# Loads of biases, second layer and expert weights placed after the last pair's token-mixing scores, with the order of the work remade

**Profiler page.** The page is one execution under the profiler, slowest core; times in us unless marked ns, Lnnn a source line. Parts: engine busy times, 40 slices in busy tenths (PEclk is TensorE's granted clock), DMA queues, the critical chain, the costliest instruction groups (busy, mean ns, idle before and its releaser), DMA issues.

```text
span 196.1 us, 3466 instructions; the slowest of 8 cores (193.0 to 196.1 us)
## 1 busy us (share of the span) xinstructions
PE 183.3 (93%) x1394; PEld 88.9 (45%) x1394; DVE 105.0 (54%) x187; ACT 114.0 (58%) x168; POOL 43.6 (22%) x52
## 2 busy tenths in 40 slices
PE   7499799979999999999999999999999999999970
PEld 3387477433334343644444535434454653433420
DVE  5633377999652079914791835221573516551292
ACT  3457667437476664387963547953964496583420
POOL 2019975000002000021000006100065460314500
PEclk9979999999999999999999999999999999999996
DMA  6869100000000260044000000800520000010011
GB/s 140 219 145 244 61 0 5 3 3 0 2 5 3 70 142 0 8 105 107 3 0 0 0 7 10 204 0 3 149 65 19 8 5 0 0 26 5 0 26 26
DMA packets 8920, 8.92 MB, mean 45 GB/s; under 512 B 6280, under 2 KB 7240, under 8 KB 8904
## 3 DMA queue, kind: packets, MB, share of 16 engines
q1 hardware_dynamic: 8616, 8.42, 17.9%
q10 hardware_dynamic: 288, 0.28, 0.4%
HBM read 7.99 MB, written 0.57 MB: 44 GB/s over the span
## 4 chain that ended last, share of the span: by engine, by line
PE 81%; DVE 6%; ACT 6%; issue 3%; POOL 1%; ACTq 0%; DVEq 0%; POOLq 0%
PE psum L961 15%; PE psum L1011 14%; PE psum L1023 14%; PE psum L950 13%; PE psum L916 5%; PE psum L1047 3%; DVE mx L754 3%; PE psum L884 3%; PE psum L986 3%; PE psum L972 2%; PE psum L1095 2%; ACT hid L430 2%; PE psum L894 1%; ACT tanh L560 1%; POOL tanh L305 1%
## 5 line engine op out<-in xcount | busy, mean ns | idle before, releaser
L754 DVE TENSOR_REDUCE mx<-psum 128x4 f32<-128x992 f32 x32 | 36.5, 1182 | 7.1 <-PE psum L986 7.1
L446 ACT ACTIVATE prob<-psum 124x992 f32<-124x992 f32 x32 | 30.4, 1000 | 8.4 <-PE psum L961 8.0
L430 ACT ACTIVATE hid<-psum 128x992 f32<-128x992 f32 x32 | 29.6, 1005 | 9.2 <-PE psum L950 9.2
L961 PE MATMUL psum<-g,nst 64*124 64x496 f32 x128 | 30.6, 591 | 0.3 <-DVE band L785 0.3
L950 PE MATMUL psum<-n2st,experts 64*128 64x496 f32 x128 | 29.3, 589 | 0.0
L1011 PE MATMUL psum<-hid,w 128*64 128x496 f32 x128 | 28.6, 585 | 0.1
L1023 PE MATMUL psum<-prob,nn 124*64 124x496 f32 x128 | 28.3, 584 | 0.0
L394 POOL TENSOR_TENSOR tanh<-tanh 124x256 f32<-124x256 f32 x12 | 9.5, 793 | 73.6 <-DVE tanh L730 73.5
L439 ACT ACTIVATE yt<-psum,biases 128x496 f32<-128x496 f32 x16 | 10.8, 674 | 18.7 <-PE psum L1011 18.7
L730 DVE TENSOR_TENSOR tanh<-psum,comb 124x512 f32<-124x512 f32 x16 | 10.9, 688 | 19.7 <-PE psum L916 16.3
L412 POOL TENSOR_TENSOR stat<-stat,root 124x4 f32<-124x4 f32 x8 | 8.9, 1121 | 55.6 <-DVE stat L698 55.3
(11 more groups left out here) (107 smaller groups left out, 199.0 us busy)
## 6 DMA issues: line engine op xcount, KB each, us to landing
rden<-rec_rows SPq DMA_DIRECT2D x16, 248.0 KB, 4.3
experts<-in_experts SPq DMA_DIRECT2D x1, 516.0 KB, 7.5
hid<-in_last SPq DMA_DIRECT2D x1, 516.0 KB, 9.4
xin<-in_x SPq DMA_DIRECT2D x1, 512.0 KB, 10.7
w<-in_W2T SPq DMA_DIRECT2D x1, 512.0 KB, 6.1
out<-xt SPq DMA_DIRECT2D x8, 62.0 KB
const<-in_const SPq DMA_DIRECT2D x1, 420.0 KB, 9.3
prob<-in_maps SPq DMA_DIRECT2D x1, 384.0 KB, 7.2
```

Source lines behind the costliest of these rows:

```text
L430: nc.scalar.activation(hid[:, e, :, :], banks_of(f"l1_{e}", p)[:, :, 0:PAIR], ACT.Relu).then_inc(drained[f"l1_{e}"], 1)
L446: nc.scalar.activation(prob[0:HALF, i, :].rearrange("p (k n) -> p k n", k=2), banks_of(f"s{i}", p)[0:HALF, :, 0:PAIR], ACT.Exp, scale=ATTN ...
L754: V.tensor_reduce(to[:, :, :, b], banks_of(f"mx{i}", p)[:, :, 0:PAIR].rearrange("p r (k s) -> p r k s", k=2), AX.X, ALU.max).then_inc(drai ...
L961: last = mm(banks_of(f"s{i}", p)[0:HALF, par, 0:PAIR], nst[rows, p % 2, b, tt, 0:HALF], g[rows, p % 2, 2 * four:2 * four + 2, b * TOKENS:( ...
```

**Old kernel.**

| | before |
|---|---|
| median of 3 runs (lowest to highest) | 197.25 us (196.26 to 197.81) |
| profiled execution: its own time | 197.9 us |
| its span on the slowest core (core 6) | 196.1 us |
| spans of the 8 cores | 193.0 to 196.1 us |
| TensorE busy | 183.3 us (93%), 1394 matmuls |
| VectorE busy | 105.0 us (54%) |
| ScalarE busy | 114.0 us (58%) |
| GpSimd busy | 43.6 us (22%) |
| chain that ended last | TensorE 81%, VectorE 6%, ScalarE 6%, issue 3% |

**Task.**

```python
# x: (64, 256, 64); C = 64, 8 heads, 8 experts of 256 hidden, 2 chosen per token
key, qry = x_win @ W_key, x_ctr @ W_qry                 # windows of 9 positions, 248 of them
score = tanh(qry[:, :, None] + key + b) @ v             # token-mixing scores
h = einsum('nwsc,nws->nwc', x_win, softmax(score, axis=2))
v = layernorm(h)                                        # attention over the 248 tokens
A = softmax(q(v) @ k(v).T * SCALE)                      # per head
h = h + concat_heads(A @ val(v)) @ Wout + bout
v = layernorm(h)                                        # mixture of experts
comb = softmax of the top 2 of (v @ Wg.T + bg), placed among the 8
h = h + sum_e comb[e] * (relu(v @ W1[e].T + b1[e]) @ W2[e].T + b2[e])
```

**Modification.** The four loads (`biases`, `W2T`, `experts`, `last`) are taken out of SyncE's first list, and stand in two functions that wait until TensorE has written the token-mixing scores (`sc`) of the last pair. SyncE calls them ahead of its first `maxima`. The orders of SyncE, GpSimd, ScalarE, VectorE and TensorE, and the bank table, are all replaced by others; `set_up_experts` stands later in VectorE's. What each step computes is unchanged.

```diff
@@ sync engine
-            late = [(biases[:, :], io["biases"]), (w2[:, :, :], io["W2T"])]
-            for to, of in late:
-                sp.dma_start(to, of).then_inc(late_loaded, 16)
-            assert len(late) == LATE_LOADS
-            sp.dma_start(experts[:, :], io["experts"]).then_inc(experts_loaded, 16)
-            sp.dma_start(last_in, io["last"]).then_inc(experts_loaded, 16)
+            def load_layer2():
+
+                until_filled(sp, "sc", PAIRS - 1)
+                sp.dma_start(biases[:, :], io["biases"]).then_inc(late_loaded, 16)
+                sp.dma_start(w2[:, :, :], io["W2T"]).then_inc(late_loaded, 16)
+
+            def load_experts():
+
+                until_filled(sp, "sc", PAIRS - 1)
+                sp.dma_start(experts[:, :], io["experts"]).then_inc(experts_loaded, 16)
+                sp.dma_start(last_in, io["last"]).then_inc(experts_loaded, 16)
...
-            maxima(0, 1); maxima(0, 0); maxima(1, 1); denominators(0); store_inverses(0); maxima(1, 0)
+            load_layer2(); load_experts(); maxima(0, 0); maxima(0, 1); maxima(1, 1); maxima(1, 0)
+            denominators(0); store_inverses(0); spread_inverses(0, 0); spread_inverses(0, 1); denominators(1)
...
@@ vector engine
-            set_up_experts(); band_weights(1); softmax_shift(2); norm1(0); softmax_norm(2); variance1(1)
-            gram_out(0, 1); norm1(1); band_weights(2); row_max(0, 4); row_max(0, 5); row_max(0, 7)
-            softmax_shift(3); row_max(0, 6); softmax_norm(3); row_max(0, 1); row_max(0, 3); band_weights(3)
-            row_max(0, 0); gram_out(1, 1); row_max(0, 2); row_max(1, 6); row_max(1, 5); row_max(1, 7)
...
+            norm1(0); band_weights(1); softmax_shift(2); gram_out(0, 1); softmax_norm(2); row_max(0, 4)
+            variance1(1); row_max(0, 0); row_max(0, 2); row_max(0, 1); norm1(1); row_max(0, 3); band_weights(2)
+            softmax_shift(3); row_max(0, 5); softmax_norm(3); row_max(0, 7); row_max(0, 6); gram_out(1, 1)
+            set_up_experts(); row_max(1, 0); row_max(1, 1); row_max(1, 6); row_max(1, 7); row_max(1, 4)
...
@@ tensor engine
-            keep_warm(0, 7); keys_queries(0); keep_warm(1, 3); set_up_maps(); keep_warm(2, 1); keys_queries(1)
-            keys_queries(2); window_scores(0); set_up_products(); window_rows(0); keys_queries(3)
-            keep_warm(3, 5); window_weights(0); window_scores(1); window_spread(0); window_rows(1)
-            keep_warm(4, 3); window_sum(0); keep_warm(5, 2); h_rows(0); window_weights(1); window_scores(2)
-            window_spread(1); window_rows(2); keep_warm(6, 3); window_sum(1); keep_warm(7, 1); norm1_cols(0)
-            h_rows(1); window_weights(2); gram(0, 1); gram(0, 0); window_spread(2); row_max(0, 4)
-            window_scores(3); row_max(0, 5); norm1_cols(1); row_max(0, 6); row_max(0, 7); window_sum(2)
-            window_rows(3); gram(1, 1); gram(1, 0); keep_warm(8, 1); row_max(0, 1); maxima(0, 1); row_max(0, 3)
-            window_weights(3); row_max(0, 2); window_spread(3); row_max(0, 0); score(0, 6); score(0, 3)
...
+            keep_warm(0, 7); keys_queries(0); keep_warm(1, 7); set_up_maps(); keys_queries(1); window_scores(0)
+            keys_queries(2); window_rows(0); set_up_products(); keys_queries(3); window_weights(0)
+            keep_warm(2, 2); window_spread(0); window_scores(1); window_sum(0); window_rows(1); keep_warm(3, 1)
+            h_rows(0); keep_warm(4, 6); window_weights(1); window_scores(2); window_spread(1); window_rows(2)
+            norm1_cols(0); window_sum(1); gram(0, 1); gram(0, 0); h_rows(1); row_max(0, 4); window_scores(3)
+            row_max(0, 0); row_max(0, 3); row_max(0, 2); window_weights(2); row_max(0, 1); window_rows(3)
+            window_spread(2); row_max(0, 5); norm1_cols(1); maxima(0, 0); row_max(0, 7); row_max(0, 6)
+            window_sum(2); gram(1, 0); gram(1, 1); window_weights(3); score(0, 4); score(0, 5); score(0, 0)
...
```

More of the change, by code:

```diff
@@ L45 @@
 PE_ORDER = [
[L46 to L49, removed]
[29 rows of a table removed]
+    ("warm", 0, 0), ("kq", 0, 0), ("warm", 1, 2), ("maps", 0, 0), ("kq", 1, 2), ("sc", 0, 3), ("kq", 2, 2),
+    ("scn", 0, 3), ("products", 0, 0), ("kq", 3, 2), ("et", 0, 3), ("warm", 2, 4), ("rp", 0, 0), ("sc", 1, 3),
+    ("agg", 0, 2), ("scn", 1, 3), ("warm", 3, 0), ("hn", 0, 2), ("warm", 4, 0), ("et", 1, 3), ("sc", 2, 0),
[29 rows of a table added]
 ]
@@ L363, in store @@
                     sp.dma_start(out_v[p, half], res[:, p, 2 * half:2 * half + 2, :]).then_inc(out_stored, 16)
-            maxima(0, 1); maxima(0, 0); maxima(1, 1); denominators(0); store_inverses(0); maxima(1, 0)
[L366 to L370, removed]
+            load_layer2(); load_experts(); maxima(0, 0); maxima(0, 1); maxima(1, 1); maxima(1, 0)
+            denominators(0); store_inverses(0); spread_inverses(0, 0); spread_inverses(0, 1); denominators(1)
+            maxima(2, 0); store_inverses(1); spread_inverses(1, 0); spread_inverses(1, 1); maxima(2, 1)
+            maxima(3, 1); maxima(3, 0); denominators(2); store_inverses(2); spread_inverses(2, 0)
+            spread_inverses(2, 1); denominators(3); store_inverses(3); spread_inverses(3, 0); store(0)
+            spread_inverses(3, 1); store(1); store(2); store(3)
             sp.wait_ge(out_stored, 2 * 16 * PAIRS)
@@ L417, in _ @@
             query_plus_key(3, 1); query_plus_key(3, 2); inverse_root(1, 0); inverse_root(2, 0)
-            inverse_root(3, 0); inverse_root(0, 1); expert_sum(0, 0); inverse_root(1, 1); expert_sum(0, 1)
-            expert_sum(0, 2); inverse_root(2, 1); expert_sum(0, 3); expert_sum(1, 0); inverse_root(3, 1)
-            expert_sum(1, 1); expert_sum(1, 2); expert_sum(1, 3); expert_sum(2, 0); expert_sum(2, 1)
+            inverse_root(3, 0); inverse_root(0, 1); inverse_root(1, 1); expert_sum(0, 0); expert_sum(0, 1)
+            inverse_root(2, 1); expert_sum(0, 2); expert_sum(0, 3); expert_sum(1, 0); expert_sum(1, 1)
+            inverse_root(3, 1); expert_sum(1, 2); expert_sum(1, 3); expert_sum(2, 0); expert_sum(2, 1)
             expert_sum(2, 2); expert_sum(2, 3)
@@ L586, in _ @@
             act.wait_ge(tok_loaded, 16)
[L587 to L605, removed]
-            scores_exp(3, 5); scores_exp(3, 4); scores_exp(3, 7); scores_exp(3, 2); norm2_cols(1)
@@ L607, in _ @@
-            scores_exp(3, 0); scores_exp(3, 3); attn_sums(3, 2); attn_sums(3, 3); attn_sums(3, 1)
-            attn_sums(3, 0); relu(1, 3); relu(1, 6); relu(1, 2); relu(1, 7); relu(1, 0); relu(1, 4); relu(1, 5)
-            relu(1, 1); h2_rows(2); squares2(2); gate_exp(1); expert_out(1, 0); expert_out(1, 1)
-            expert_out(1, 2); expert_out(1, 3); norm2_cols(2); squares2(3); h2_rows(3); relu(2, 4); relu(2, 0)
-            relu(2, 7); relu(2, 2); relu(2, 3); relu(2, 6); relu(2, 1); norm2_cols(3); gate_exp(2); relu(2, 5)
@@ L612, in _ @@
-            expert_out(2, 1); expert_out(2, 2); expert_out(2, 0); relu(3, 4); gate_exp(3); relu(3, 1)
-            relu(3, 0); relu(3, 5); relu(3, 3); relu(3, 2); expert_out(2, 3); expert_out(3, 0); expert_out(3, 1)
-            expert_out(3, 2); relu(3, 6); relu(3, 7); expert_out(3, 3)
+            keys_queries(0); window_tanh(0, 0); window_tanh(0, 1); window_tanh(0, 2); set_up_maps()
+            keys_queries(1); score_rows(0); keys_queries(2); window_tanh(1, 0); window_exp(0); window_tanh(1, 1)
@@ new lines, in _ @@
+            set_up_products(); window_weights(0); window_tanh(1, 2); keys_queries(3); window_tanh(2, 0)
+            score_rows(1); window_out(0); window_tanh(2, 1); window_exp(1); squares1(0); window_tanh(2, 2)
+            window_weights(1); window_tanh(3, 0); score_rows(2); norm1_cols(0); window_tanh(3, 1); window_out(1)
+            window_exp(2); window_tanh(3, 2); gram_out(0, 0); squares1(1); score_rows(3); window_weights(2)
+            norm1_cols(1); maxima(0, 0); window_exp(3); window_out(2); gram_out(1, 0); window_weights(3)
@@ new lines, in _ @@
+            scores_exp(0, 4); scores_exp(0, 5); scores_exp(0, 0); maxima(0, 1); attn_sums(0, 2)
+            scores_exp(0, 1); scores_exp(0, 6); scores_exp(0, 3); scores_exp(0, 7); attn_sums(0, 0)
+            scores_exp(0, 2); attn_sums(0, 3); maxima(1, 1); maxima(1, 0); attn_sums(0, 1); squares1(2)
+            scores_exp(1, 2); scores_exp(1, 5); scores_exp(1, 3); norm1_cols(2); scores_exp(1, 6)
+            scores_exp(1, 1); scores_exp(1, 0); scores_exp(1, 4); scores_exp(1, 7); gram_out(2, 0)
@@ new lines, in _ @@
+            attn_sums(1, 0); attn_sums(1, 3); attn_sums(1, 2); attn_sums(1, 1); maxima(2, 0); window_out(3)
+            squares2(0); h2_rows(0); squares1(3); scores_exp(2, 0); scores_exp(2, 1); scores_exp(2, 4)
+            scores_exp(2, 5); attn_sums(2, 0); maxima(2, 1); norm2_cols(0); norm1_cols(3); attn_sums(2, 2)
+            relu(0, 0); gram_out(3, 0); relu(0, 4); relu(0, 7); relu(0, 1); scores_exp(2, 7); relu(0, 6)
```

(105 more changed lines are left out.)

**Predicted.** TensorE, busy 93% of the span, was taken to bound the kernel. From 197.25 us: -0.8 early gain, +1.5 wait for negated maxima, +0.5 VectorE's subtraction, -0.5 fillers gave 197.9 us; range 194.8 to 200.6 us.

**Effect.** New time over old: 1.0113, so slower.

The changed kernel takes 199.44 us (median of 4 runs, 199.24 to 199.65) against 197.39 us before (median of 4): ratio 1.0113, 95% interval 1.0069 to 1.0157. It is slower by about 2 us. This ratio, and those of the experiments, leave out executions that were slow because cores of a die ran at a disturbed clock. The profiled execution took 199.31 us; its spans were 195.5 to 197.5 us (before: 193.0 to 196.1 us).

The account below looks back on a forecast made before the run.

Parts of the forecast that it names:

- the likeliest case: Whole kernel: time within 1% of the kernel before, chance 0.42.
- the one with a third of the chances: Whole kernel: slower by over 1%, chance 0.33.
- the two costs of the late loads: At 34 to 45 us: TensorE waits for negated maxima, 1.5 us likely; VectorE waits at its subtraction, 0.5 us.
- The early gain: Start of kernel: removing the loads gives back a 1.16 us issue gap and 1.22 us of VectorE, counted 0.5 to 1 us.
- The store of the first negated maxima queues behind the loads: Maxima issued at 39.9 us, needed by first scores at 42.39 us: TensorE waits 0 to 3 us, 1.5 likely.
- VectorE meets its subtraction of the loaded `last` array near the landing: At about 44 us, VectorE nearly full but with slack from 50 us on: 0.5 us lost.
- The new order of the rest moves no work on or off TensorE: Rest of kernel: apart from three fewer warming products, same work and same form of tail; 0, give or take 1.5 us.
- the forecast's faster case: New order fills 2.5 us of TensorE idle at 35 to 48 us, shorter tail adds 1 us: 194 us; faster chance 0.25.
- warming products in the stalls: Fillers that the new order puts in the stalls: 0.5 us taken off the sum.

Follow-up runs that it names:

- Two edits on VectorE's order: Changed kernel with idle time filled: residual of pair 2 ahead of pair 1's gate ranks (198.40 us); or residual and three weighings of pair 0 ahead (199.99 us).

**Why the prediction was right about the side and wrong about the cause.**

The prediction was 197.9 us, range 194.8 to 200.6, with within 1% as the likeliest case. The kernel took 199.44 us against 197.39 us before, 1.1% slower: inside the range, and just beyond the 1% that divides the likeliest case from the one with a third of the chances (the interval, 0.7 to 1.6%, holds both). That the forecast of a small loss came true is luck in part: the two costs of the late loads that it added, 1.5 and 0.5 us, did not occur, and the new order, which it put at nothing, cost about 2 us.

The main cause of the outcome is the new order of the work, not the new place of the loads. With the new orders kept and the four loads put back at the start, the kernel took 199.69 us, 1.2% more than the kernel before, just as with the loads late (1.1%). With the old orders kept and only the loads late, it lost 0.4%.

- **The early gain: the loads' absence cannot bring the first steps forward, 0.5 to 1 us.** For the loads the size was about right, in medians of the 8 cores of one execution each: the last pair's token-mixing scores came at 29.3 us with the loads late and at 29.8 us with the loads early, both under the new orders, and at 31.4 us instead of 32.3 us under the old ones. But the new orders alone brought them from 32.3 to 29.8 us, which the prediction did not count.
- **The store of the first negated maxima queues behind the loads: 1.5 us of TensorE waiting.** This did not happen in the changed kernel: with the token-mixing scores 3 us earlier the loads landed at 39.4 us in the slowest core, and the first attention scores, at 41.9 us there, show no wait for a DMA. It is a true mechanism, though: with the old orders and only the loads late, TensorE waited 1.1 to 2.7 us for that store in seven of the 8 cores (1.5 us at the median of all), and its clock dipped to 0.52 on the mean of 5 us in core 2.
- **VectorE meets its subtraction of the loaded `last` array near the landing: 0.5 us.** It came to it at 43.1 us, 3.7 us behind the landing, and did not wait; no cost from it was seen.
- **The new order of the rest moves no work on or off TensorE, so 0, give or take 1.5 us.** This is the step that failed. It compared amounts of work and not who waits for whom. From the last pair's token-mixing scores to the first attention score the stretch went from 7.95 to 11.08 us, and from there to the end from 153.74 to 155.62 us. In the first of these, three reductions of row maxima (1.18 us each) stand in a row on a full VectorE while TensorE has filled its banks: from 30 to 35 us it was busy 2.65 us of 5 where it had been busy 4.88 (core 2). VectorE was full there before too (4.97 of 5 us), with the same three reductions in a row; new is that TensorE got to them 3 us ahead, and the first attention score did not come sooner for it (40.6 us, before 40.2 us). The idle time that the forecast's faster case wanted to fill, 2.5 us of TensorE from 35 to 48 us, was 1.5 us in the trace of the kernel before (busy 11.47 of 13 us). Nor did the 0.5 us appear that it took off for warming products in the stalls: TensorE's idle time grew.
- **The clock**, which the prediction did not speak of, made that idle time dearer. Behind it the granted clock fell to half (1.2 of 2.4 GHz) for 3.4 or 6.8 us, according to the core. With repeated products put into the waits it stayed full, the stretch fell from 11.1 to 9.7 us, and the kernel was 0.9% faster than with the new orders and the loads first, though it computed more. So about 1.4 us of the 3.1 us are the clock; the other 1.7 us are the time in which TensorE waited, or in that run repeated products. The Trainium skill, TensorE: Matmul & The Clock Gate, section Why this matters for your kernels, warns of idle gaps between bursts of products, as the clock then drops. The trace shows a drop behind idle time too, though no single wait was longer than 1.3 us: in core 2 the four waits ahead of it were 2.7 us together.

What stays open is how the new order makes the 1.9 us from the first attention score to the end, which are nearly all of the net loss. They are the same in all 8 cores (155.58 to 155.68 us) and, at the median, with the loads first (155.63 us), so they belong to the order too. From the traces alone: TensorE's waits behind 89 us grew by 1.2 us, the spread of the last pair, 0.6 us, moved behind the first scores, the part behind the last product shrank from 6.0 to 5.2 us, and about 0.9 us are left. TensorE changes between kinds of product 115 times instead of 105 there. Products of the attention sums and of the second layer start in pairs, 0.41 us apart in most places; where a product of another kind follows, it starts after 0.51 us or more in 20 places, where there were 11 (cores 0, 2 and 5 alike). Nine times 0.1 us is, as an estimate, the 0.9 us; no run tested it. Two edits on VectorE's order each took a wait of TensorE away there, 0.7 us for a residual in both and in the second also the wait that had followed it, and each brought a longer one: 0.94 us for the next weighing, and 1.81 us for a norm. No single misplaced call was found that explains it.

**What to carry to other kernels.**

When a change replaces the order of every engine, the moved transfer in its title may be the smallest part: keep the new order and undo the transfer, and keep the old order and do the transfer, before explaining either. Compare stretches between fixed points in all cores (here 7.95 us in every core against 10.9 to 12.0 us), not times of the slowest core. A front that ran 3 us ahead gained nothing here, because the engine behind it (VectorE, busy 5.00 of 5 us) was full, and TensorE's waits there were paid twice where its clock fell after them. And a stretch that holds most of the net loss may have no single cause: here two edits moved its waits and shortened nothing.

**What the runs showed of the hardware.**

Filling the idle time with repeated products kept the clock full at 30 to 40 us, but some cores then ended with a reduced one. Windows of core 2 and then of core 0 of the same execution (stretch, length, busy us of TensorE, its weight loads, VectorE, ScalarE and GpSimd with their instructions, granted clock, DMA share, GB/s):

```profile
180.00:195.00 15.00, 11.20 (x50) 4.16 (x46) 5.97 (x12) 3.69 (x5) 1.27 (x2) 0.81 0.05 10
```

```profile
180.00:195.00 15.00, 8.31 (x44) 3.33 (x40) 5.97 (x12) 3.61 (x5) 0.46 (x1) 0.93 0.08 17
```

Core 2 (and core 3) held a granted clock of 0.81 from about 176 us to the end of the work, and the stretch from the first attention score to the end was 157.9 and 157.8 us in them, against 155.6 us in the other six. (The 0.93 of core 0 is 1.00 up to 189 us, where its products end, and less behind them.) It also struck cores 0 and 1 of the kernel in which VectorE's norm of pair 1 stood earlier, without any filling (157.8 and 157.9 us). In 6 of the 10 executions of the kernel with the idle time filled, two neighbouring cores of a die showed a mean granted clock of 0.974 to 0.978, and these took 199.03 to 200.48 us; the other four took 197.39 to 197.91 us, about as much as the kernel before on that chip (median 197.9 us). That is why the median of 199.04 us lies 1.6 us above the lowest time. Of the 19 executions of the kernel before there, one had such a pair (0.89). Whether the filling makes this more frequent was not tried on its own.
